# Graph attention and expert layers on one core: weights split a stage ahead, scores by a product of the weights, masks kept in DRAM

## The chip, the core and the metric

The kernel runs on one core of a Trainium2 chip. The metric is the time of one execution in device microseconds. Engines are named as in the profile: PE is TensorE's matmul, PEld its weight load, DVE is VectorE, ACT is ScalarE, POOL is GpSimd, SP is SyncE, which issues most DMAs. L12 is line 12 of the kernel.

## What is computed

A matrix x of 1354 nodes by 256 features and a 0/1 adjacency `adj` (1354 x 1354) go through four graph layers with a feed-forward layer behind each; every layer normalises its input and adds its result to x (the reference, cut; `ln` is the normalisation without parameters):

```python
x = x + gnn0(ln(x), adj);  x = x + nibbles(ln(x))
# second graph layer
h = x @ edge_w
e = where(adj > 0, h @ h.T, -9e15)
att = softmax(x @ node_w, axis=0) * softmax(e, axis=1)
out = adj * att @ (x @ weight) + bias
# third graph layer
s1, s2 = (h @ W[:256]) @ a_w, (h @ W[256:]) @ a_w
e = s1[:, None] + s2[None, :] + a_b
e = where(e >= 0, e, 0.2 * e)
e = where(adj > 0, e, -9e15)
out = softmax(e, axis=1) @ (h @ fc_w + fc_b)
# fourth graph layer, twice, with W_stack[0] and W_stack[1]
Wh, Ws = split(x @ W, 2)
a = softmax(Wh @ Ws.T) * adj
x = leaky_relu(a @ Wh + x, 0.01)
```

The second and third feed-forward layers send each row to the best two of 8 experts; the fourth is a shared and a routed gated layer.

## The kernel before

**Stages.** The program is a chain of stages, each a graph layer or a feed-forward layer, the fourth graph layer in two halves, `L3a` and `L3b`. Each engine has its own program, written out in order; between stages stands `stage_end` (L368), so work of a stage starts when the one before has ended, and semaphores order the rest. The 1354 rows are 11 tiles of 128 (the last of 74 valid rows), the 256 features KD = 2 blocks. x is kept in SBUF as `resid`.

**Products in three parts.** An fp32 operand is split: ScalarE copies it to `_hi` in fp32r, VectorE subtracts that to give `_lo`. `product` (L561) then issues three matmuls, and so the profile's lines L563, L564 and L565 are most of TensorE's work:

```python
eng.matmul(o, lhs[0], rhs[0], start=start, stop=False)
eng.matmul(o, lhs[0], rhs[1], start=False, stop=False)
return eng.matmul(o, lhs[1], rhs[0], start=False, stop=stop)
```

**A graph layer, first part.** VectorE normalises the eleven rows (`norm_vector`, L586). Then comes a list of items (`graph_items`, L374) that goes through a ring of four PSUM banks: TensorE makes item k, ScalarE copies its high part, VectorE takes the low part, and TensorE may use the bank again. The items are: transposes of pairs of rows (`turn`, L608), after the second of them the splitting of the weights (`weights`, no TensorE work: ScalarE copies `w_raw` to `w_hi`, VectorE makes `w_lo`), the features q (and in the fourth layer the keys k: 6 items each, of KD halves and 3 column chunks), the 11 value tiles, and in the third layer the three chunks of the neighbour scores s2. The weights are loaded by SP at the start of the stage (`load_weights`, L1024). In the third layer VectorE first makes the attention vectors from `attn_raw` (L827) and their replicas over the partitions (`rep_hi`, `rep_lo`), which TensorE multiplies with the turned x to get s2 in every partition.

**A graph layer, row loop.** For row tile r: scores of 1354 columns (TensorE, three groups; in the third layer VectorE, L895, from s2 and from a copy scaled by 0.2 that ScalarE makes, L783), mask and row maximum (VectorE: `front` in the second and fourth layer, `edge_mask` L902 and `masked_max` L909/L910 in the third), exponent (ScalarE, L788), in the second and fourth layer the product with the adjacency row (GpSimd, L1015), transposes in three groups (TensorE, L683), split of these (`hi` on ScalarE, L797; `lo` on VectorE, L938), product with the values (`mix`), and `back` (VectorE, L948), which scales and adds to `resid`. The turned groups of row r are handled LAG = 2 steps behind its scores. In the second layer GpSimd adds the bias to `resid` (L1008) before its first product with the adjacency. SP loads the adjacency rows into three buffers (`load_adjacency`, L1058) and, in between, the first expert weights of the next stage.

**Expert layers.** `moe_tensor`, `moe_scalar`, `moe_vector` step through 29 slots of 128 rows, and a slot's result is stored by an indirect DMA. At the end SP waits for the results, loads them back in row order (`load_results`, L1402), and VectorE adds them to `resid` (L1775, L1780).

## Time and profile before

| what | value |
|---|---|
| time, median of 3 runs | 1330.51 us (1329.96 to 1335.22) |
| time of the profiled execution | 1331.97 us |
| its span | 1330.3 us |
| PE, PEld busy | 1108.4 us (83%), 961.7 us (72%) |
| DVE, ACT, POOL busy | 818.1 (61%), 563.9 (42%), 296.2 (22%) |
| chain that ended last | PE 65%, issue 12%, DVE 11%, DMA 7% |

The page tells which engine is busy over the whole span; what a change is worth is read from its stage. The trace, cut where one stage ends and the next begins (us; busy time of each engine; PEclk is the granted TensorE clock, 1.00 being 2.4 GHz and 0.50 the lower level, 1.2 GHz):

| stage | from, to | length | PE | DVE | ACT | POOL | PEclk |
|---|---|---|---|---|---|---|---|
| first graph layer | 0, 54.9 | 54.9 | 39.31 | 44.98 | 9.86 | 11.49 | 1.00 |
| nibble layer | 54.9, 81.0 | 26.1 | 8.89 | 20.65 | 5.20 | 6.21 | 0.68 |
| second graph layer | 81.0, 214.7 | 133.7 | 120.62 | 81.25 | 48.30 | 40.94 | 0.95 |
| second expert layer | 214.7, 499.8 | 285.1 | 237.74 | 177.42 | 167.99 | 67.86 | 0.91 |
| third graph layer | 499.8, 608.5 | 108.7 | 79.39 | 93.19 | 60.42 | 0.27 | 0.87 |
| third expert layer | 608.5, 841.8 | 233.3 | 187.11 | 143.71 | 113.15 | 58.93 | 0.88 |
| fourth graph layer, first half | 841.8, 978.6 | 136.8 | 127.12 | 72.49 | 49.61 | 32.23 | 0.96 |
| fourth graph layer, second half | 978.6, 1119.7 | 141.1 | 127.26 | 81.61 | 53.62 | 32.32 | 0.98 |
| last layer | 1119.7, 1330.3 | 210.6 | 180.97 | 102.78 | 55.73 | 45.97 | 0.93 |

How to read a row of a timeline in the section of rows: when an instruction started, how long it took, its engine, line, operation and tiles, and in brackets how long the engine had been idle before it and what ended that idle time.

### The profile page before, as it was taken

What the parts mean: (1) busy time and instruction counts of PE and PEld (TensorE: products, weight loads), DVE (VectorE), ACT (ScalarE), POOL (GpSimd) and SP (SyncE); (2) the same over time, 40 slices, a digit from 0 to 9 for tenths busy, and PEclk for the clock granted to TensorE, in tenths of its full rate; (3) what the DMA queues carried; (4) which work ended last, traced back from release to release, by engine and by line L of the source; (5) the groups of instructions that cost most, each with busy time, mean ns of one, the idle gap of its engine ahead of it and who ended that gap; (6) DMA issues with size and microseconds to landing.
All of it is one profiled execution on the core that took longest, in us unless ns stands there. A gap on an engine that the chain in (4) does not pass through costs nothing.

```text
span 1330.3 us, 20391 instructions
## 1 busy us (share of the span) xinstructions
PE 1108.4 (83%) x6592; PEld 961.7 (72%) x6624; DVE 818.1 (61%) x1787; ACT 563.9 (42%) x921; POOL 296.2 (22%) x266
## 2 busy tenths in 40 slices
PE   5669996499999935786599996599979995878998
PEld 4558996388888824776377774489968995768886
DVE  7866665666666647994666663745454577564433
ACT  1134333377677724662455563443333342444110
POOL 2142331132232200000133331013301332151011
PEclk9869998699999977896799999699999998898999
DMA  8323604511011123716111112212122312031010
GB/s 284 102 84 148 232 34 138 178 36 35 32 37 34 32 92 129 280 34 212 48 44 43 47 44 88 102 42 85 34 79 87 130 54 98 3 111 38 25 33 28
DMA packets 56525, 113.61 MB, mean 85 GB/s; under 512 B 8724, under 2 KB 39362, under 8 KB 55688
## 3 DMA queue, kind: packets, MB, share of 16 engines
q1 hardware_dynamic: 45960, 90.05, 19.4%
q0 software_dynamic: 7648, 19.77, 4.7%
q10 hardware_dynamic: 2848, 2.88, 0.6%
q8 instruction: 41, 0.67, 0.2%
q14 instruction: 28, 0.23, 0.1%
HBM read 94.40 MB, written 18.29 MB: 85 GB/s over the span
## 4 chain that ended last, share of the span: by engine, by line
PE 65%; issue 12%; DVE 11%; DMA 7%; POOL 2%; ACT 2%; SPq 0%; DVEq 0%; POOLq 0%; another core or an unknown queue 0%; ACTq 0%
PE psum L563 15%; PE psum L565 14%; PE psum L564 14%; PE psum L1500 7%; PE psum L683 3%; PE psum L1483 3%; PE psum L1102 2%; DMA x_rows<-normed 2%; PE psum L1476 1%; DVE pt_lo L938 1%; PE psum L1463 1%; DVE probs L909 1%; DVE probs L895 1%; PE psum L608 1%; DMA adj_rows<-in_adj 1%
## 5 line engine op out<-in xcount | busy, mean ns | idle before, releaser
L1714 DVE TENSOR_TENSOR w_up_lo<-expert_w,w_up_hi 128x1024 fp32r<-128x1024 f32 x116 | 142.0, 1225 | 80.4 <-ACT w_up_hi L1547 76.8
L938 DVE TENSOR_TENSOR pt_lo<-psum,pt_hi 128x512 fp32r<-128x512 f32 x132 | 81.0, 639 | 125.6 <-ACT pt_hi L797 125.5
L1015 POOL TENSOR_TENSOR probs<-probs,adj_rows 128x1354 f32<-128x1354 f32 x33 | 96.0, 2910 | 267.5 <-ACT probs L788 267.5
L797 ACT CAST pt_hi<-psum 128x512 fp32r<-128x512 f32 x132 | 69.3, 551 | 200.1 <-PE psum L683 173.7
L563 PE MATMUL psum<-values_hi,pt_hi 128*128 128x256 f32 x484 | 141.5, 292 | 10.3 <-DVE pt_lo L938 10.3
L1547 ACT CAST w_up_hi<-expert_w 128x1024 fp32r x116 | 121.3, 1048 | 42.9 <-DVE target_row L1704 28.2
L565 PE MATMUL psum<-values_hi,pt_lo 128*128 128x256 f32 x484 | 137.3, 284 | 0.0
L564 PE MATMUL psum<-values_lo,pt_hi 128*128 128x256 f32 x484 | 136.9, 283 | 0.0
L1798 POOL DMA_INDIRECT y_rows<-slot_y,target_row x58 | 57.2, 987 | 269.6 <-DVE slot_y L1741 269.6
L1500 PE MATMUL psum<-expert_w,ht_rest 128*128 x464 | 110.2, 380 | 0.8 <-ACT ht_rest L1576 0.8
L563 PE MATMUL psum<-w_up_hi,xt_hi 128*128 128x512 f32 x232 | 108.4, 467 | 1.4 <-issue 1.2
L563 PEld LDWEIGHTS psum<-values_hi,pt_hi 128*128 128x128 f32 x484 | 92.2, 190 | 11.6 <-issue 11.6
L608 PE MATMUL psum<-ident,normed 128*128 128x128 f32 x132 | 29.2, 391 | 80.6 <-DVE normed L586 59.8
L1500 PEld LDWEIGHTS psum<-expert_w,ht_rest 128*128 128x128 f32 x464 | 86.8, 192 | 10.8 <-issue 1.0
L564 PEld LDWEIGHTS psum<-values_lo,pt_hi 128*128 128x128 f32 x484 | 92.3, 191 | 0.0
L565 PE MATMUL psum<-w_up_hi,xt_lo 128*128 128x512 f32 x232 | 92.2, 398 | 0.0
L565 PEld LDWEIGHTS psum<-values_hi,pt_lo 128*128 128x128 f32 x484 | 92.2, 191 | 0.0
L564 PE MATMUL psum<-w_up_lo,xt_hi 128*128 128x512 f32 x232 | 91.7, 395 | 0.0
L683 PE MATMUL psum<-ident,probs 128*128 128x128 f32 x484 | 68.9, 282 | 24.1 <-ACT probs L788 18.9
L608 PEld LDWEIGHTS psum<-ident,normed 128*128 128x128 f32 x132 | 23.7, 209 | 84.7 <-issue 66.0
L1794 POOL DMA_INDIRECT slot_x<-x_rows,source_row x58 | 65.2, 1125 | 83.2 <-DVE source_row L1702 62.0
L683 PEld LDWEIGHTS psum<-ident,probs 128*128 128x128 f32 x484 | 56.5, 145 | 27.1 <-ACT probs L788 13.8
...
## 6 DMA issues: line engine op xcount, KB each, us to landing
adj_rows<-in_adj SPq DMA_DIRECT2D x40, 677.0 KB, 4.5
...
adj_t_rows<-in_adj_t SPq DMA_DIRECT2D x10, 677.0 KB, 8.1
...
```

The source lines that it names most:

```text
L563: eng.matmul(o, lhs[0], rhs[0], start=start, stop=False)
L564: eng.matmul(o, lhs[0], rhs[1], start=False, stop=False)
L565: return eng.matmul(o, lhs[1], rhs[0], start=False, stop=stop)
L608: ins = pe.transpose(psum[:, k % RING, kb * 256 + j * P:kb * 256 + (j + 1) * P], normed[:, i + j, kb * P:(kb + 1) * P], ident[:])
L683: ins = pe.transpose(psum[:, turn_bank(x, n_), j * P:(j + 1) * P], probs[:, r % NPROB, cols], ident[:])
L797: a.copy(pt_hi[:, n_ % NPT, 0:w_], psum[:, turn_bank(x, n_), 0:w_]).then_inc(s.pt_hi_ready, 1)
L938: v.tensor_tensor(pt_lo[:, n_ % NPT, 0:w_ * P], psum[:, turn_bank(x, n_), 0:w_ * P], pt_hi[:, n_ % NPT, 0:w_ * P].bitcast(F32), ALU.subtra ...
L1015: ins = p.tensor_tensor(probs[:, r % NPROB, 0:N], probs[:, r % NPROB, 0:N], adj_rows[:, r % NADJ, :], ALU.mult)
L1500: pe.matmul(o, ht_rest[:, (b - split) * P:(b - split + 1) * P], one(down[x][:, e, b, :]), start=b == 0, stop=False)
L1547: a.copy(up_hi_of[x][parity][:, :, cols], up_w[:, e, :, cols].rearrange("p o k n -> p (o k) n")).then_inc(s.w_hi, 1)
L1714: v.tensor_tensor(up_lo_of[x][parity][:, :, cols], up_w[:, e, :, cols].rearrange("p o k n -> p (o k) n"), up_hi_of[x][parity][:, :, cols]. ...
L1794: p.indirect_dma_start(slot_x[:, parity, :], None, x_rows, bass.IndirectOffsetOnAxis(source_row[:, k:k + 1], 0)).then_inc(s.x_loaded[parit ...
```

## The change

1. **Weights a stage ahead.** `load_weights` of a graph layer now runs in the stage before it, on SP, and so does the split (`weights_hi` on ScalarE, `weights_lo` on VectorE): the second layer's in the nibble stage, the third's (with `attention_weights`) and the fourth's first half's at the end of the expert layer before, the second half's inside the first half's row loop. The first three adjacency or mask rows are loaded ahead too. In SBUF the buffers of the later layers move so that these weights have a place of their own.
2. **Fourth layer's scores.** (x Wh)(x Ws)^T is made as (x G) x^T with G = Wh Ws^T. G is made once per half by four plain matmuls (`gram_tensor`) from transposed weights that the host passes in, and split. q = x G, the keys are the turned x itself, and the six key items go.
3. **Third layer.** The second layer's mask rows (bf16) are stored to DRAM and the third loads them in place of the adjacency. Leaky relu is one VectorE operation, max(s2 + 0.8 s1, 0.2 s2), whose row has the same softmax as before, since 0.2 s1 is the same in a whole row; ScalarE's scaled copy goes. GpSimd adds the bias to `resid`, and not VectorE to the values. The first two rows' masked maxima stand between the value tiles, and the row loop has an order of its own.
4. **Normalising.** In the graph layers but the last half, four rows are normalised ahead, and then two before each pair's split.

The diff, cut to its core:

```diff
             items = [("turn", i) for i in range(0, TILES, 2)]
-            items.insert(2, ("weights",))
             if layer in ("L1_gnn", "L3a", "L3b"):
-                items += [("features", "q", mb, c) for c in range(3) for mb in range(KD)]
-            if layer in ("L3a", "L3b"):
-                items += [("features", "k", mb, c) for c in range(3) for mb in range(KD)]
-            items += [("values", t) for t in range(TILES)]
+                items += [("features", mb, c) for c in range(3) for mb in range(KD)]
             if layer == "L2_gnn":
                 items += [("s2", c) for c in range(3)]
+            items += [("values", t) for t in range(TILES)]
             return items
...
+        def norm_row(v, t, dst):
+            v.tensor_scalar(dst[:, t, 0:D], resid[:, t, :], mean_var[:, t, 0:1], rstd[:, t:t + 1],
+                            ALU.subtract, ALU.mult).then_inc(rows_normed, 1)
+
...
+        def attention_weights(v):
+            s, b = gs, gb["L2_gnn"]
...
+                    to = w_raw[:, kb, D:D + 1] if half == 0 else attn_w[:, 1, kb:kb + 1]
+                    ins = v.tensor_tensor_reduce(a_prod[:, half, kb, :], attn_raw[:, half, kb, :], a_row[:], 1.0, 0.0,
+                                                 ALU.mult, ALU.add, to)
+            vstep(v, ins)
+            for kb in range(KD):
+                vstep(v, v.tensor_scalar(rep_hi[:, kb, :], ones[:], attn_w[:, 1, kb:kb + 1], None, ALU.mult))
+                ins = v.scalar_tensor_tensor(rep_lo[:, kb, :], ones[:], attn_w[:, 1, kb:kb + 1],
+                                             rep_hi[:, kb, :].bitcast(F32), ALU.mult, ALU.subtract)
+            ins.then_inc(s.w_step, 1)
+
+        def weights_hi(a, x):
+            s, b = gs, gb[x]
+            a.wait_ge(s.w_loaded, b["w_loaded"] + 16 * w_dmas[x])
+            if x in ("L1_gnn", "L2_gnn"):
+                a.wait_ge(s.cleared, b["cleared"] + 1)
+            if x == "L2_gnn":
+                a.wait_ge(s.w_step, prepared(x, "attn"))
+            a.copy(w_hi[:, :, 0:w_cols[x]], w_raw[:, :, 0:w_cols[x]]).then_inc(s.w_step, 1)
+
+        def weights_lo(v, x):
+            v.wait_ge(gs.w_step, prepared(x, "hi"))
+            v.tensor_tensor(w_lo[:, :, 0:w_cols[x]], w_raw[:, :, 0:w_cols[x]], w_hi[:, :, 0:w_cols[x]].bitcast(F32),
+                            ALU.subtract).then_inc(gs.w_step, 1)
...
+        def gram_tensor(pe, x):
+            pe.wait_ge(gs.w_step, prepared(x, "lo"))
+            for half in range(KD):
+                for kb in range(KD):
+                    ins = pe.matmul(psum[:, GRAM_BANK, half * D:(half + 1) * D], w_turned[:, 0, kb, half * P:(half + 1) * P],
+                                    w_turned[:, 1, kb, :], start=kb == 0, stop=kb == KD - 1)
+            ins.then_inc(gs.w_step, 1)
...
+        def gram_hi(a, x):
+            a.wait_ge(gs.w_step, prepared(x, "gram"))
+            a.copy(w_hi[:, :, D:2 * D], psum[:, GRAM_BANK, :].rearrange("p (k n) -> p k n", k=KD)).then_inc(gs.w_step, 1)
...
+        def gram_lo(v, x):
+            v.wait_ge(gs.w_step, prepared(x, "gram_hi"))
+            v.tensor_tensor(w_lo[:, :, D:2 * D], psum[:, GRAM_BANK, :].rearrange("p (k n) -> p k n", k=KD),
+                            w_hi[:, :, D:2 * D].bitcast(F32), ALU.subtract).then_inc(gs.w_step, 1)
...
+                if it[0] != "turn" and items[k - 1][0] == "turn":
+                    pe.wait_ge(s.w_step, prepared(x, PREPARED[x][-1]))
...
-            keys = pairs(k_hi, k_lo) if x in ("L3a", "L3b") else q
...
+            early = {7: [lambda: exp(0)], 10: [lambda: exp(1)]} if x == "L2_gnn" else {}
...
+            for r in range(TILES if x == "L2_gnn" else 0):
+                for c in range(NG):
+                    hi(r, c)
+                if r + 2 < TILES:
+                    exp(r + 2)
+            for i in range(0 if x == "L2_gnn" else TILES + LAG):
...
+                if x == "L3a" and i == 5:
+                    weights_hi(a, "L3b")
...
+            if x == "L3a":
+                gram_hi(a, "L3b")
...
+                pr, mk = probs[:, r % NPROB, 0:N], mask_rows[:, r % NADJ, :]
+                if r >= NPROB:
+                    v.wait_ge(s.turned, b["turned"] + (r - NPROB + 1) * NG)
...
+                v.wait_ge(s.item_done, b["item_done"] + where[("values", r)] + 1)
+                vstep(v, v.scalar_tensor_tensor(pr, s2_row[:], s1[:, r:r + 1], s2_fifth[:], ALU.add, ALU.max))
+                v.wait_ge(s.adj_loaded[r % NADJ], b["adj_loaded"][r % NADJ] + 16 * (r // NADJ + 1))
+                vstep(v, v.tensor_tensor_reduce(pr, pr, mk, 1.0, LOWEST, ALU.add, ALU.max, chunk_max[:, r, 0:1]))
+                v.tensor_scalar(neg_max[:, r:r + 1], chunk_max[:, r, 0:1], -1.0, None, ALU.mult).then_inc(s.max_ready, 1)
+
...
+                mb = mask_bias[:, r % NMASK, :]
                 if x == "L1_gnn":
                     v.wait_ge(s.adj_loaded[r % NADJ], b["adj_loaded"][r % NADJ] + 16 * (r // NADJ + 1))
-                    vstep(v, v.tensor_scalar(mb, ad, 0.0, NEG_BIG, ALU.is_le, ALU.mult))
+                    if r >= NMASK:
+                        v.wait_ge(s.mask_stored[r % NMASK], 16 * (r // NMASK))
+                    v.tensor_scalar(mb, ad, 0.0, NEG_BIG, ALU.is_le, ALU.mult).then_inc(s.row_prepared, 1)
+                    v.wait_ge(s.row_prepared, b["row_prepared"] + r + 1)
...
-            for i in range(TILES + LAG + 1):
+            for r in range(TILES if x == "L2_gnn" else 0):
+                lo(r, 0)
+                if r + 2 < TILES:
+                    masked_max(r + 2)
+                lo(r, 1)
+                lo(r, 2)
+                if r >= 1:
+                    back(r - 1)
+                if r >= 2:
+                    v.wait_ge(s.mixed_taken, b["mixed_taken"] + r - 1)
+                    row_stats(v, r - 2)
+            if x == "L2_gnn":
+                back(TILES - 1)
+                v.wait_ge(s.mixed_taken, b["mixed_taken"] + TILES - 1)
+                row_stats(v, TILES - 2)
...
+                if x == "L3a" and i == 7:
+                    weights_lo(v, "L3b")
...
+            if x == "L3a":
+                gram_lo(v, "L3b")
...
-            if x == "L1_gnn":
+            if x in ("L1_gnn", "L2_gnn"):
                 p.wait_ge(s.w_loaded, b["w_loaded"] + 16 * w_dmas[x])
-                p.wait_ge(rows_normed, rows_at[x] + TILES)
                 for t in range(TILES):
-                    p.tensor_tensor(resid[:, t, :], resid[:, t, :], bias_row[:], ALU.add)
+                    p.wait_ge(rows_normed, rows_at[x] + t + 1)
+                    ins = p.tensor_tensor(resid[:, t, :], resid[:, t, :], bias_row[:], ALU.add)
+                    if x == "L2_gnn":
+                        ins.then_inc(s.row_prepared, 1)
...
+                put(w_raw[:, :, 0:D], rows(d["L3_gnn_W_stack"][l])[:, :, 0:D])
+                put(w_turned[:], d["w_turned"][:, l])
...
+            if x == "L2_gnn":
+                q.dma_start(mask_rows[0:rows, r % NADJ, :], mask_dram[r * P:r * P + rows, :]).then_inc(s.adj_loaded[r % NADJ], 16)
...
+                q.dma_start(adj_rows[0:rows, r % NADJ, :], d["adj"][r * P:r * P + rows, :]).then_inc(s.adj_loaded[r % NADJ], 16)
...
+            for r in range(NADJ, TILES):
+                if x == "L2_gnn":
...
+                    q.wait_ge(s.probs_ready, b["probs_ready"] + r - NADJ + 1)
+                load_rows(q, x, r)
+                if x == "L1_gnn":
+                    store_mask(q, r - NADJ)
...
+        def store_mask(q, r):
+            s, b = gs, gb["L1_gnn"]
+            rows = LAST if r == TILES - 1 else P
+            q.wait_ge(s.row_prepared, b["row_prepared"] + r + 1)
+            q.dma_start(mask_dram[r * P:r * P + rows, :], mask_bias[0:rows, r % NMASK, :]).then_inc(s.mask_stored[r % NMASK], 16)
...
+                pe.wait_ge(s.h_kept, begun["h_kept"] + SLOTS * NH_)
+                gram_tensor(pe, "L3a")
...
+            if x == "L1_ffn":
+                attention_weights(v)
+            weights_lo(v, NEXT[x])
+            if x == "L2_ffn":
+                gram_lo(v, "L3a")
...
+                    load_weights(sp, "L1_gnn")
+                    for r in range(NADJ):
+                        load_rows(sp, "L1_gnn", r)
...
+                    if x == "L3a":
+                        sp.wait_ge(gs.probs_ready, gb[x]["probs_ready"] + TILES)
+                        for r in range(NADJ):
+                            load_rows(sp, "L3b", r)
...
+                    sp.wait_ge(ml[x].y_ready, mb[x]["y_ready"] + SLOTS)
+                    load_weights(sp, after)
                     load_results(sp, x)
+                    if after == "L2_gnn":
+                        for i in range(NMASK):
+                            sp.wait_ge(gs.mask_stored[i], 16 * len(range(i, TILES, NMASK)))
+                    for r in range(NADJ):
+                        load_rows(sp, after, r)
```

How the order of instructions moves, at three places.

VectorE, the third layer's row loop, one period (`pt_lo` are the turned groups' low parts, `leaky` ScalarE's scaled copy, `s_132` the row's own score). Before:

```order
L938 TENSOR_TENSOR pt_lo<-psum,pt_hi 128x512 x2
L902 TENSOR_SCALAR mask_bias<-adj_rows 128x1354
L895 SCALAR_TENSOR_TENSOR probs<-s_row,s_132,leaky 128x1354
L938 TENSOR_TENSOR pt_lo<-psum,pt_hi 128x384
L944 RECIPROCAL row_scale<-row_sum 128x1
L948 SCALAR_TENSOR_TENSOR resid<-psum,row_scale,resid 128x256
L909 ISA probs,chunk_max<-probs,mask_bias 128x1354
L909 ISA chunk_max 128x1
L910 TENSOR_SCALAR neg_max<-chunk_max 128x1
L570 BN_STATS stats<-resid 128x6
```

Now:

```order
L959 TENSOR_TENSOR pt_lo<-psum,pt_hi 128x512
L889 SCALAR_TENSOR_TENSOR probs<-s_row,s_132,s_fifth 128x1354
L891 ISA probs,chunk_max<-probs,mask_rows 128x1354
L891 ISA chunk_max 128x1
L892 TENSOR_SCALAR neg_max<-chunk_max 128x1
L959 TENSOR_TENSOR pt_lo<-psum,pt_hi 128x512
L959 TENSOR_TENSOR pt_lo<-psum,pt_hi 128x384
L965 RECIPROCAL row_scale<-row_sum 128x1
L971 SCALAR_TENSOR_TENSOR resid<-psum,row_scale,resid 128x256
L576 BN_STATS stats<-resid 128x6
```

The mask operation is gone, and scores and masked maximum of row r+2 stand together behind the first group of row r.

VectorE, end of the second expert layer. Before (L1741 keeps the last slot's result, L1775 is the first that takes up the loaded results):

```order
L1741 COPY slot_y<-psum 128x256
L1775 SCALAR_TENSOR_TENSOR resid<-gathered,gate,resid 128x256 x4
L1780 TENSOR_TENSOR resid<-resid,gathered 128x1024
```

Now:

```order
L1808 COPY slot_y<-psum 128x256
L646 ISA a_prod,w_raw<-attn_raw,a_row 128x256
...
L650 TENSOR_SCALAR rep_hi<-ones,attn_w 128x128
L651 SCALAR_TENSOR_TENSOR rep_lo<-ones,attn_w,rep_hi 128x128
L666 TENSOR_TENSOR w_lo<-w_raw,w_hi 128x2x258
L1847 SCALAR_TENSOR_TENSOR resid<-gathered,gate,resid 128x256 x4
L1852 TENSOR_TENSOR resid<-resid,gathered 128x1024
```

The attention weights' products, their replicas and the low half of the weights stand between the last slot and the results.

SP, end of the second expert layer, after the change:

```order
L1433 DMA expert_w<-in_L_ffn_W 128x8x256 x8
L1064 DMA w_raw<-in_L_gnn_fc_w 128x2x256
L1064 DMA attn_raw<-in_L_gnn_W 128x4x256
L1064 DMA bias_row<-in_L_gnn_fc_b 128x256
L1064 DMA a_row<-in_L_gnn_a_w 128x256
L1064 DMA ab<-in_L_gnn_a_b 128x1
L1463 DMA gathered<-y_rows 128x4x256 x4
...
L1094 DMA mask_rows<-mask_dram 128x1354 x4
```

Before, the five weight loads stood behind the result loads and the end of the stage; now they stand ahead of the result loads.

## Rows read from the trace of the kernel before

**Rows 1.** Timeline, second graph layer's start: start us, us, instruction [idle before <-releaser]
```profile
90.00 1.46 DVE L861 TENSOR_TENSOR w_lo<-w_raw,w_hi 128x1028 fp32r<-128x1028 f32 x1 [2.42 <-ACT w_hi L754]
...
92.11 0.79 PE L563 MATMUL psum<-turned_hi,w_hi 128*128 128x512 f32 x1
...
88.96 8.64 POOL L1010 TENSOR_TENSOR resid<-resid,bias_row 128x256 f32<-128x256 f32 x11 [7.68 <-DMA bias_row<-in_L_gnn_bias]
```

**Rows 2.** Timeline, fourth layer's start, VectorE and TensorE
```profile
848.28 1.21 DVE L861 TENSOR_TENSOR w_lo<-w_raw,w_hi 128x1024 fp32r<-128x1024 f32 x1
...
850.15 0.79 PE L563 MATMUL psum<-turned_hi,w_hi 128*128 128x512 f32 x1
```

**Rows 3.** Timeline, second layer's row loop, SP and VectorE; page, DMA issues
```profile
125.48 0.34 SPq L1058 DMA_DIRECT2D adj_rows<-in_adj  x1
...
136.99 0.86 DVE L919 TENSOR_SCALAR mask_bias<-adj_rows 128x1354 bf16<-128x1354 f32 x1
...
adj_rows<-in_adj SPq DMA_DIRECT2D x40, 677.0 KB, 4.5
```

**Rows 4.** Timeline, third layer's weights: SP, VectorE, ScalarE
```profile
499.78 0.37 SPq L1024 DMA_DIRECT2D w_raw<-in_L_gnn_fc_w  x1
...
508.19 0.42 DVE L827 CUSTOM_DVE_ANT_0 a_prod<-attn_raw,a_row 128x256 bf16<-128x256 f32 x1 [3.01 <-DMA ab<-in_L_gnn_a_b]
...
511.06 0.62 ACT L754 CAST w_hi<-w_raw 128x516 fp32r<-128x516 f32 x1 [6.40 <-DVE rep_lo L832]
```

**Rows 5.** Timeline, end of the second expert layer, SP and VectorE
```profile
481.89 3.08 SPq L1402 DMA_DIRECT2D gathered<-y_rows  x5
...
487.63 1.67 DVE L1775 SCALAR_TENSOR_TENSOR resid<-gathered,gate,resid 128x256 f32<-128x256 f32 x4 [8.44 <-DMA gathered<-y_rows]
```

**Rows 6.** Timeline, third layer: first value product, first low half
```profile
513.65 0.56 PE L563 MATMUL psum<-w_hi,turned_hi 128*128 128x258 f32 x1
...
536.06 1.28 DVE L938 TENSOR_TENSOR pt_lo<-psum,pt_hi 128x512 fp32r<-128x512 f32 x2
```

**Rows 7.** Timeline, third layer's row loop, VectorE
```profile
589.94 1.27 DVE L938 TENSOR_TENSOR pt_lo<-psum,pt_hi 128x512 fp32r<-128x512 f32 x2
591.12 0.86 DVE L902 TENSOR_SCALAR mask_bias<-adj_rows 128x1354 bf16<-128x1354 f32 x1
591.89 1.62 DVE L895 SCALAR_TENSOR_TENSOR probs<-s_row,s,leaky 128x1354 f32<-128x1354 f32 x1
...
594.50 1.56 DVE L909 CUSTOM_DVE_ANT_0 probs<-probs,mask_bias 128x1354 f32<-128x1354 f32 x1
...
596.50 1.27 DVE L938 TENSOR_TENSOR pt_lo<-psum,pt_hi 128x512 fp32r<-128x512 f32 x2
```

**Rows 8.** The same stretch, ScalarE
```profile
596.28 1.42 ACT L788 ACTIVATE probs<-probs,neg_max 128x1354 f32<-128x1354 f32 x1
```

**Rows 9.** Timeline, end of the third expert layer, TensorE and VectorE
```profile
818.66 1.99 PE L1500 MATMUL psum<-expert_w,ht_rest 128*128 x8 [0.78 <-ACT ht_rest L1576]
...
829.61 1.67 DVE L1775 SCALAR_TENSOR_TENSOR resid<-gathered,gate,resid 128x256 f32<-128x256 f32 x4 [8.39 <-DMA gathered<-y_rows]
```

**Rows 10.** Timeline, fourth layer, first half, TensorE: features, last turn
```profile
859.04 0.39 PE L563 MATMUL psum<-turned_hi,w_hi 128*128 128x512 f32 x1
...
866.71 0.28 PE L563 MATMUL psum<-w_hi,turned_hi 128*128 128x256 f32 x1
...
970.77 1.03 PE L683 MATMUL psum<-ident,probs 128*128 128x128 f32 x8
```

**Rows 11.** Timeline, fourth layer, second half: TensorE, ScalarE
```profile
985.08 0.44 PE L608 MATMUL psum<-ident,normed 128*128 128x128 f32 x2 [3.01 <-DVE w_lo L861]
985.68 0.79 PE L563 MATMUL psum<-turned_hi,w_hi 128*128 128x512 f32 x1 [0.16 <-DVE turned_lo L865]
...
988.64 0.59 ACT L765 CAST q_hi<-psum 128x512 fp32r<-128x512 f32 x1 [2.71 <-PE psum L565]
```

**Rows 12.** Windows: stretch, us, busy us (count) PE PEld DVE ACT POOL, PEclk, DMA share, GB/s
```profile
986.00:988.00 2.00, 2.00 (x6) 1.52 (x6) 1.15 (x3) 0.00 (x0) 0.00 (x0) 0.50 0.49 203
```

296 lines of the change are left out of this document (133 added, 163 removed).

## Prediction

> **What bounds the kernel now.** First the table of stages: in the scored graph layers (the second, and both halves of the fourth) TensorE is busy for nearly the whole row loop, and their slack lies in the first ten microseconds. In the third layer VectorE is busier than TensorE. So three things can pay: the starts of the graph layers, the third layer's row loop, and TensorE work that the fourth no longer does. Then the timelines of each engine at these places, and at the ends of the two expert layers, to which work is moved.
>
> **Second graph layer (stage from 81.0).** Its first feature product starts at 92.11, since VectorE splits the weights, asked for at the stage's start, only at 90.00 [rows 1]. Now they are split a stage earlier. What is left is normalise, transpose, split. The fourth layer shows that without a DMA wait: stage from 841.8, first product at 850.15, so 8.35 us [rows 2]. Stepping the new order (six rows normalised, then two per transposed pair) through the same durations gives 8.15. So the start moves from 92.11 to 89.15: -2.95. GpSimd's eleven bias additions, 8.64 us in all [rows 1], now lie under the normalising. The split of 1028 columns took 1.46 beside them [rows 1], that of 1024 without them 1.21 [rows 2]: a factor of 1.2. On eleven rows of 0.33 us that is 0.7, and most of them lie under the additions: I take +0.5 (bounds 0 and 2). Term: **-2.4**. The Trainium skill, "GPSIMD Engine Reference", section "Key points", says that GpSimd shares its SBUF interfaces with VectorE and contends with its instructions of two SBUF inputs or of a two-port mode; it names no price, and the factor above is the trace's.
>
> The split itself goes to the stage before, where VectorE waits 3.6 us for the first hidden layer: no cost; without that gap 1.5. The stored masks add one DMA of 0.35 MB per row. The store of row 1, say, is issued behind the load at 125.48, and its buffer is needed at 136.99 [rows 3]: 11 us of room. I take 0; a DMA that took longer would cost the rest (rival 3).
>
> **End of the second expert layer.** Five weight loads are now issued when the last product is ready (478.7), and VectorE may not touch the results before it has made the attention weights and the low half. In the old place the loads were issued at 499.78 and had landed at 508.19: 8.4 us. The attention products and replicas took until ScalarE's copy at 511.06, so 2.8, and the copy 0.62 [rows 4]; the low half, 516 columns, takes about half of the 1.46 of [rows 1]. From 478.8 the loads land at 487.2 and VectorE is free at 491.2. It took up the results at 487.63 [rows 5] and then worked without a gap to the stage's end. Term: **+3.5**. Lower bound +0.5: the weights find empty queues and land 3 us sooner. Upper +5.5: the result loads, issued at 481.89 and landed 5.7 later [rows 5], start only behind the weights.
>
> **Third graph layer (stage from 499.8).** First product before: 513.65 [rows 6], 13.85 after the start; now 8.15 as above. The products for the neighbour scores come first (2.6, 1.4 and 0.9, the first at half clock), then eleven value tiles of 0.72; with two rows' scores slipped in on VectorE the last tile is done 28.2 after the start. TensorE has idled by then, so the first eleven transposes take 2.5, and the first low half starts at 29.9. It was at 536.06, 36.26 after the start [rows 6]: -6.4, and +0.5 for the bias additions, which this layer gets too.
>
> Row loop: the period was 596.50 - 589.94 = 6.56, all VectorE, back to back [rows 7]. The mask operation goes (0.77 from its start to the next one's), which leaves 5.8. But ScalarE's exponent of row r+2 now stands ahead of its copy of row r+1. That ring is: low half 0.60, leaky scores 1.65, masked maximum until the exponent 1.78 (594.50 to 596.28), exponent 1.43, copy and hand-over 0.62 [rows 7, 8] = 6.1. TensorE needs 5.3 per row. So I take 6.1; bounds 5.8 and 6.56. From the first low half to the tenth row's: 60.4 before, 6.6 + 8 x 6.1 = 55.4 now. ScalarE's slope (1.44 per row) falls away off the path. The last 12.0 us stay. Term: -6.4 + 0.5 - 5.0 = **-10.9**.
>
> **End of the third expert layer.** Two loads, ScalarE's copy, VectorE's low half, four products of two plain weight matrices, and their split: landed 825.7, copied 826.3, low half 827.0, products 829.1 (0.5 each at half clock; at full clock eight such take 1.99 [rows 9]), split 830.5. The results were taken up at 829.61 [rows 9]. Term: **+0.9** (0 to 3).
>
> **Fourth layer, first half.** q is now x times the product of both weights and the keys are x itself, so six of twelve feature items fall. They ran from 859.04 to the first value product at 866.71 [rows 10]: -7.67, plain TensorE time. The start gains 0.2. Four plain products for the next half stand ahead of the last row's transposes at 970.77 [rows 10]: +1.0 (four of 0.25; bounds 0 and 2). VectorE's last split lies behind its last row: +0.65. Term: **-6.2**.
>
> **Fourth layer, second half.** The same -7.67. Besides, TensorE waited 3.01 us for the split of the late weights, started its first product at 985.68 and had its result up only at 988.64 [rows 11], since the granted clock had fallen to 0.50 (1.2 GHz) [rows 12]. Now the third pair's split frees the bank at 982.05: -3.6. TensorE's longest gap is then 0.7, so I expect the full clock to hold: -1.9 (bounds 0 and -1.9). Term: **-13.2**.
>
> **Sum.** -2.4 + 3.5 - 10.9 + 0.9 - 6.2 - 13.2 = -28.3. From the profiled execution's 1331.97 that gives 1303.7; this execution lies 1.46 above the median of the runs shown, so against the median of 1330.51 it is **1302.2 us**.
>
> **Rivals.**
> 1. *The third layer keeps its pace, and the clock falls anyway.* For: the ring through ScalarE is only 0.46 shorter than the old period, and hand-overs that no row shows may fill that. Against: ScalarE and TensorE both have more room than before. Price: 9 x 0.46 = 4, plus 1.9: 1308.
> 2. *The weights hold up the results.* In both expert layers they now stand ahead of the results on SP's queue. For: 1 MB and 0.75 MB, and the results are waited for by VectorE. Against: SP has 3 us before it may ask for the results. Price: both upper bounds, 2.0 and 2.1 above my terms, with the upper bound of the additions in two layers (3.0): 1309. The Trainium skill, "DMA: Bandwidth & Descriptors", section "Queues, rings and completion order", says that an engine consumes the descriptors of one ring in order, which is this rival's rule.
> 3. *Slower: the mask buffer becomes the wait.* In the second layer VectorE may write row r's mask only when row r-3's store has landed, and TensorE's score banks wait behind VectorE. Eight rows each pay what the store takes beyond 11 us. 28.3 / 8 = 3.5 us per row cancels all, so a store of 14.5 us; one of 20 us gives 1302 + 8 x 9 = 1374. For: the same queue carries 2 MB of expert weights per row there. Against: the store is issued ahead of them, and loads of twice its size landed in 4.5 [rows 3].
> 4. *More.* The additions cost nothing (-1.0), the weights land sooner (-3.0), the period is 5.85 (-2.0): 1296.
>
> **Chances.** Forecast, within 4 us, 0.45; rival 1 0.17; rival 2 0.15; rival 4 0.15; rival 3 0.03; less than 0.5% either way 0.03; gains outside these cases 0.02. Half a percent (6.7 us) is about what a measurement of this kernel can tell from no change. Faster 0.94, same 0.03, slower 0.03. The range, 1293 to 1312, reaches past rivals 1, 2 and 4 and leaves rival 3 out.
>
> **What would show it.** Stage lengths: second graph layer 131.3 (133.7 before), third 97.8 (108.7), fourth 130.6 and 127.9 (136.8, 141.1), second expert layer 288.6 (285.1), third 234.2 (233.3). In the third layer's loop the copy of row r+1 starts right behind the exponent of row r+2, every 6.1 us. The granted clock stays 1.00 at the start of the last half. I am wrong if the mask operation waits for a DMA from the fourth row on, if the results of an expert layer are taken up over 6 us later than before, or if the third layer's period stays at 6.5.

## The result, and the profile after

The changed kernel takes **1312.19 us** in the median (1308.92 to 1314.31, 4 runs) against 1330.75 for the kernel before (4 runs): a ratio of 0.9852, interval 0.9819 to 0.9885. So it is faster by 1.5%, three times what a measurement of this kernel can tell from no change, and some 10 us slower than the 1302.2 forecast. The ratio times the median before of 1330.51 is 1310.8, inside the range of 1293 to 1312; the raw median lies 0.2 outside it. The profiled execution took 1310.34 us, with a span of 1308.6. The two profiled executions lie 21.6 us apart and the medians 18.6: the profile before is of an execution 1.2 us above its median, the one after of one 1.9 below. So the stages below account for a pair that lies 3 us further apart than the medians.

The page's first lines after the change: span, busy time of each engine, and the chain that ended last by engine.

```profile
span 1308.6 us, 20215 instructions
...
PE 1105.5 (84%) x6536; PEld 955.4 (73%) x6568; DVE 809.1 (62%) x1757; ACT 544.3 (42%) x900; POOL 305.3 (23%) x275
...
PE 58%; issue 17%; DVE 12%; DMA 5%; POOL 4%; ACT 2%; POOLq 0%; SPq 0%; another core or an unknown queue 0%; DVEq 0%; ACTq 0%
```

TensorE's busy time hardly moved (1108.4 before) although twelve feature items fell, and GpSimd's rose by 9. As before, the page does not tell where the time went; the stages do. The trace after, cut at the same places: stretch, length, busy us (instructions) of PE, PEld, DVE, ACT, POOL, then the granted clock, the DMA share and GB/s.

```profile
0.00:54.30 54.30, 39.12 (x202) 33.45 (x203) 44.96 (x113) 9.86 (x24) 11.53 (x47) 1.00 0.69 236
54.30:80.20 25.90, 8.77 (x33) 7.46 (x33) 21.80 (x103) 6.25 (x17) 6.32 (x2) 0.67 0.32 107
80.20:213.70 133.50, 121.56 (x811) 110.96 (x811) 83.10 (x230) 47.59 (x84) 40.41 (x23) 0.95 0.37 131
213.70:501.00 287.30, 237.89 (x1399) 199.57 (x1415) 180.83 (x284) 168.70 (x255) 67.95 (x62) 0.90 0.25 78
501.00:602.00 101.00, 82.43 (x590) 76.06 (x590) 84.49 (x165) 45.66 (x79) 8.36 (x13) 0.87 0.24 89
602.00:836.70 234.70, 191.47 (x944) 150.00 (x959) 145.45 (x245) 114.60 (x170) 58.94 (x61) 0.87 0.28 90
836.70:968.30 131.60, 121.92 (x814) 112.50 (x814) 68.90 (x192) 46.63 (x82) 32.14 (x12) 0.96 0.19 63
968.30:1098.00 129.70, 119.29 (x806) 110.77 (x806) 76.62 (x193) 49.42 (x85) 32.22 (x12) 0.97 0.19 70
```

| stage | before | after | moved | forecast |
|---|---|---|---|---|
| first graph layer and nibble layer | 81.0 | 80.2 | -0.8 | 0 |
| second graph layer | 133.7 | 133.5 | -0.2 | -2.4 |
| second expert layer | 285.1 | 287.3 | +2.2 | +3.5 |
| third graph layer | 108.7 | 101.0 | -7.7 | -10.9 |
| third expert layer | 233.3 | 234.7 | +1.4 | +0.9 |
| fourth, first half | 136.8 | 131.6 | -5.2 | -6.2 |
| fourth, second half | 141.1 | 129.7 | -11.4 | -13.2 |
| last layer | 210.6 | 210.6 | 0 | 0 |

The spans differ by 21.7 us, the forecast sum was 28.3. Most of the missing 6.6 us lies at the starts of the second and the third graph layer. A stage's length also varies between executions where its instructions are the same: the second expert layer took 287.0 to 290.6 us in the eight profiles, this one and seven of the experiments, that have the same instructions there. So lengths are read here together with the wait that an edit moves. The timeline of the second one after the change (start, length, engine, line, operation, tiles, and the idle time before):

```profile
81.96 3.68 DVE L593 TENSOR_SCALAR normed<-resid,mean_var,rstd 128x256 f32<-128x256 f32 x6
...
82.52 4.39 POOL L1045 TENSOR_TENSOR resid<-resid,bias_row 128x256 f32<-128x256 f32 x6 [2.06 <-DVE normed L593]
...
91.01 0.78 PE L569 MATMUL psum<-turned_hi,w_hi 128*128 128x512 f32 x1
```

Six rows take 3.68 us here, 0.61 each, and GpSimd adds the bias to the same rows beside them. In the fourth layer, where GpSimd adds nothing, the same six take 2.03:

```profile
838.40 2.03 DVE L593 TENSOR_SCALAR normed<-resid,mean_var,rstd 128x256 f32<-128x256 f32 x6
...
844.66 0.78 PE L569 MATMUL psum<-turned_hi,w_hi 128*128 128x512 f32 x1
```

So the first feature product starts 10.8 us after the stage's start in the second layer and 8.0 after it in the fourth, where 8.15 had been stepped out.

The end of the second expert layer after the change: GpSimd's last store of results, SP's loads, VectorE.

```profile
478.50 0.97 POOL L1870 DMA_INDIRECT y_rows<-slot_y,target_row  x1 [7.34 <-DVE slot_y L1808]
...
477.79 0.37 SPq L1064 DMA_DIRECT2D w_raw<-in_L_gnn_fc_w  x1
...
479.73 0.43 SPq L1064 DMA_DIRECT2D ab<-in_L_gnn_a_b  x1
483.12 2.99 SPq L1463 DMA_DIRECT2D gathered<-y_rows  x5
...
484.36 0.42 DVE L646 CUSTOM_DVE_ANT_0 a_prod<-attn_raw,a_row 128x256 bf16<-128x256 f32 x1 [6.14 <-DMA ab<-in_L_gnn_a_b]
...
488.80 1.67 DVE L1847 SCALAR_TENSOR_TENSOR resid<-gathered,gate,resid 128x256 f32<-128x256 f32 x4 [0.21 <-DMA gathered<-y_rows]
```

The work on the attention weights fell into a wait: VectorE was through with it 0.21 us before the results landed. But SP, which waits for the last store before it issues the result loads, issued them 3.65 us after that store's issue had ended (479.47 to 483.12). Before, these were 1.45 us: GpSimd's last store ran from 479.47 to 480.44, and the loads went out at 481.89 [rows 5]. From the last slot's copy to the stage's end it took 21.0 us before and 23.2 now, and all that lies ahead of that copy 263.9 in both: the whole 2.2 us of the stage lie in this tail.

The third layer, from the last value tiles to the first low half, and one period of its row loop. VectorE, TensorE; then ScalarE and VectorE:

```profile
529.13 1.62 DVE L889 SCALAR_TENSOR_TENSOR probs<-s_row,s,s_fifth 128x1354 f32<-128x1354 f32 x1
...
532.59 0.42 DVE L916 TENSOR_TENSOR values_lo<-psum,values_hi 128x256 fp32r<-128x256 f32 x1
...
535.36 0.69 DVE L959 TENSOR_TENSOR pt_lo<-psum,pt_hi 128x512 fp32r<-128x512 f32 x1 [1.89 <-ACT pt_hi L848]
...
533.52 4.61 PE L748 MATMUL psum<-ident,probs 128*128 128x128 f32 x22 [4.56 <-DVE values_lo L916]
...
588.12 1.43 ACT L819 ACTIVATE probs<-probs,neg_max 128x1354 f32<-128x1354 f32 x1 [2.14 <-DVE neg_max L892]
...
589.54 0.56 ACT L848 CAST pt_hi<-psum 128x512 fp32r<-128x512 f32 x1
...
590.14 0.69 DVE L959 TENSOR_TENSOR pt_lo<-psum,pt_hi 128x512 fp32r<-128x512 f32 x1
```

The copy stands right behind the exponent and the low half right behind the copy, every 6.09 us: the ring of the forecast. The first low half, with which the loop begins, came 34.4 us after the stage's start, though (36.3 before [rows 6], 30.4 in the forecast with its 0.5 for the additions). TensorE idled 4.56 us until two value tiles' low halves were done, which stood behind the second row's scores and maximum.

The product of the two weights, at half clock in the third expert layer and at full clock in the fourth layer's first half:

```profile
819.52 3.75 PE L675 MATMUL psum<-w_turned 128*128 128x256 f32 x8 [6.19 <-DVE w_lo L666]
...
958.16 1.89 PE L675 MATMUL psum<-w_turned 128*128 128x256 f32 x8
```

The source has four matmuls, the profile counts eight instructions, and 3.75 and 1.89 us are nearly twice the 2.1 and 1.0 that the forecast had.

### The profile page after: what moved, and what is told of

Read it like the earlier page. It is cut to its first block, busy times and chain, and to the rows that moved or that the text cites. A ratio compares the mean times of both kernels' runs of the same rounds, so it can differ in the third digit from the quotient of the medians.

```text
span 1308.6 us, 20215 instructions
## 1 busy us (share of the span) xinstructions
PE 1105.5 (84%) x6536; PEld 955.4 (73%) x6568; DVE 809.1 (62%) x1757; ACT 544.3 (42%) x900; POOL 305.3 (23%) x275
## 4 chain that ended last, share of the span: by engine, by line
PE 58%; issue 17%; DVE 12%; DMA 5%; POOL 4%; ACT 2%; POOLq 0%; SPq 0%; another core or an unknown queue 0%; DVEq 0%; ACTq 0%
PE psum L569 13%; PE psum L571 12%; PE psum L570 12%; PE psum L1561 7%; PE psum L1544 3%; POOL probs L1052 3%; PE psum L748 2%; PE psum L1159 2%; DMA x_rows<-normed 2%; PE psum L1537 1%; DVE probs L889 1%; DVE probs L891 1%; DVE normed L593 1%; PE psum L1524 1%; DVE stats L576 1%
## 5 line engine op out<-in xcount | busy, mean ns | idle before, releaser
L1561 PEld LDWEIGHTS psum<-expert_w,ht_rest 128*128 128x128 f32 x464 | 86.8, 192 | 10.8 <-issue 1.0
L620 PE MATMUL psum<-ident,normed 128*128 128x128 f32 x132 | 32.0, 394 | 66.1 <-DVE normed L593 58.9
L819 ACT ACTIVATE probs<-probs,neg_max 128x1354 f32<-128x1354 f32 x44 | 63.0, 1431 | 49.3 <-DVE neg_max L953 25.0
```

The lines of the kernel that those rows point to most:

```text
L819: a.activation(probs[:, r % NPROB, 0:N], probs[:, r % NPROB, 0:N], ACT.Exp, bias=neg_max[:, r:r + 1], accum_out=row_sum[:, r:r + 1]).then_ ...
L1561: pe.matmul(o, ht_rest[:, (b - split) * P:(b - split + 1) * P], one(down[x][:, e, b, :]), start=b == 0, stop=False)
```

## The experiments

All are edits to the changed kernel; where one builds on another, the text says so. The totals are of single executions, with the kernel before on the same chip in brackets; only the last two kernels were run five times. Where one edit moves 2 us, the reading is the wait that it moves and its stage's length in the profile, since the total also holds what the other stages do.

### GpSimd's additions behind the normalising

```diff
                 p.wait_ge(s.w_loaded, b["w_loaded"] + 16 * w_dmas[x])
+                p.wait_ge(rows_normed, rows_at[x] + TILES)
                 for t in range(TILES):
-                    p.wait_ge(rows_normed, rows_at[x] + t + 1)
```

> Edit: GpSimd's bias additions wait until all eleven rows are normalised, in the second and third graph layer. Theory (the additions slow VectorE's normalising while they run beside it, 0.61 us a row in place of the 0.33 of the fourth layer): rows back to 0.33, first feature product 8.0 to 8.5 us after the stage's start in place of 10.8, second graph layer 133.5 -> 130.5 to 131.5, third 101.0 -> 98 to 99, about 5 us in all. Rival (the slow part is the hand-over in the new interleaved order, the additions are not its cause): rows stay at 0.6, nothing is won. Second rival (the contention only moves): the low halves of the turned pairs and of q lengthen beside the additions by as much, 0 to 1 us won per layer.

1304.56 us (1329.10 before). Second graph layer 130.7, third 97.5 (98 to 99 expected). The second layer's timeline:

```profile
82.76 2.03 DVE L593 TENSOR_SCALAR normed<-resid,mean_var,rstd 128x256 f32<-128x256 f32 x6
...
91.17 0.69 DVE L905 TENSOR_TENSOR q_lo<-psum,q_hi 128x512 fp32r<-128x512 f32 x1 [1.03 <-ACT q_hi L832]
...
88.70 7.70 POOL L1045 TENSOR_TENSOR resid<-resid,bias_row 128x256 f32<-128x256 f32 x11 [7.44 <-DVE normed L593]
```

Rows are back at 0.34 us, and the additions (0.70 each) now lie beside low halves that read PSUM. These did not lengthen: q_lo takes 0.69, as before. So the contention is real: it costs 2.8 us in the second layer, which is all of the missing gain there (forecast 131.3), and 3.5 us in the third (forecast 97.8), where the first low half now comes 30.9 us after the stage's start in place of 34.4. Both rivals fall. The Trainium skill, "SBUF — State Buffer", section "SBUF: two separate sides", says that VectorE and GpSimd share one port pair as an exclusive lock, and that VectorE needs it in a two-port mode or with two SBUF inputs. The trace fits that: 0.61 against 0.34 for a row read from SBUF and written there, no change for an operation with one input in PSUM. Whether the normalising runs in a two-port mode, and whether an instruction waits for a whole one of the other engine, no run here shows.

### The second row's maximum behind the last value tile

```diff
-            early = {5: [lambda: masked_max(0)], 8: [lambda: masked_max(1)]} if x == "L2_gnn" else {}
+            early = {5: [lambda: masked_max(0)], 10: [lambda: masked_max(1)]} if x == "L2_gnn" else {}
```

> Edit: the second row's scores and masked maximum stand behind the last value tile (ten), not behind tile eight, on VectorE. Theory (the row loop starts late because the last two value tiles wait 3.4 us behind that maximum, and TensorE with them): first transposes of the loop 3 us earlier, first low half 34.4 us after the stage's start -> 32 to 33, third graph layer 101.0 -> 99.0 to 99.7. Rival (VectorE's own work sets the start, its order does not matter): first low half within 0.5 us of before and the stage at 101.

1313.70 us (1329.10). Third graph layer 101.1, first low half 34.5 after its start: the rival's numbers. TensorE, ScalarE:

```profile
530.95 2.61 PE L748 MATMUL psum<-ident,probs 128*128 128x128 f32 x11 [1.19 <-DVE values_lo L916]
...
534.26 1.42 ACT L819 ACTIVATE probs<-probs,neg_max 128x1354 f32<-128x1354 f32 x1 [4.10 <-DVE neg_max L892]
...
535.68 1.43 ACT L848 CAST pt_hi<-psum 128x512 fp32r<-128x512 f32 x3
```

The transposes did come sooner after the stage's start (29.1 us against 32.5), but their copy waited on ScalarE behind the second row's exponent, until 535.68. One wait had been taken away, and the next one of the same chain ended at the same time.

### That row's exponent behind the copies, too

```diff
-            early = {7: [lambda: exp(0)], 10: [lambda: exp(1)]} if x == "L2_gnn" else {}
+            early = {7: [lambda: exp(0)]} if x == "L2_gnn" else {}
...
                 for c in range(NG):
                     hi(r, c)
+                if r == 0:
+                    exp(1)
```

> Edit: as the run with the second row's maximum behind the last value tile, and on ScalarE that row's exponent stands behind the three copies of the first row's transposes, not ahead of them. In that run TensorE began the transposes 1.8 us sooner, but the first copy waited behind the exponent until 1.4 us later. Theory (that exponent was the next wait in the same chain): first low half 34.4 -> 32.0 to 32.8 us after the stage's start, third graph layer 101.0 -> 99.0 to 99.8. Rival (VectorE's sum up to the third row's maximum, or the second row's later exponent, sets it all the same): first low half earlier, but the first mixed row and the stage within 0.5 us of before.

1311.02 us (1334.88). Third graph layer 99.3, with the edit of the run before in it. The first low half starts 31.4 us after the stage's start (504.8), 3.0 us sooner, of which 1.7 are left at the stage's end:

```profile
534.10 0.59 ACT L848 CAST pt_hi<-psum 128x512 fp32r<-128x512 f32 x1 [2.15 <-PE psum L748]
...
536.27 1.42 ACT L819 ACTIVATE probs<-probs,neg_max 128x1354 f32<-128x1354 f32 x1 [0.20 <-DVE neg_max L894]
...
536.16 0.69 DVE L961 TENSOR_TENSOR pt_lo<-psum,pt_hi 128x512 fp32r<-128x512 f32 x1
```

So the order of these two steps on two engines is worth 1.7 us, and the first edit alone was worth nothing (101.1). The second edit alone was not run. These 1.7 us come on top of the additions' 3.5; both together are more than the 3.2 that the third layer misses.

### The copy of the next row ahead of the exponent

```diff
-                for c in range(NG):
+                for c in range(0 if r == 0 else 1, NG):
                     hi(r, c)
+                if r + 1 < TILES:
+                    hi(r + 1, 0)
                 if r + 2 < TILES:
                     exp(r + 2)
```

> Edit: in the third layer's row loop ScalarE copies the first group of row r+1 before the exponent of row r+2, not behind it. Theory (the period of 6.09 us is the ring low half, scores, maximum, exponent, copy, as predicted, and VectorE alone needs 5.7): period 5.68 to 5.8, third graph layer 101.0 -> 98.2 to 98.9. Rival (TensorE or the three buffers of turned groups bound the loop at nearly the same place): the copy waits for its buffer, period 6.0 or more, stage above 100.3.

1313.29 us (1334.88). Third graph layer 98.7. The period is 5.92, not the 5.7 expected. ScalarE's copy still waits 2.15 us for TensorE, but that is not what bounds the loop: in the later rows VectorE has no idle time in front of any operation. ScalarE, VectorE:

```profile
550.93 0.59 ACT L848 CAST pt_hi<-psum 128x512 fp32r<-128x512 f32 x1 [2.15 <-PE psum L571]
...
575.69 0.42 DVE L576 BATCH_NORM_STATS2 stats<-resid 128x6 f32<-128x256 f32 x1
576.02 0.68 DVE L961 TENSOR_TENSOR pt_lo<-psum,pt_hi 128x512 fp32r<-128x512 f32 x1
...
581.94 0.68 DVE L961 TENSOR_TENSOR pt_lo<-psum,pt_hi 128x512 fp32r<-128x512 f32 x1
```

The ring through ScalarE was what bound the loop, as forecast; without it VectorE's own work binds, and that is 5.92 us per row, where the prediction had 5.8 and the expectation 5.7. The total did not fall: the third expert layer took 236.0 in this run and the last layer 216.1 (234.7 and 210.6 in the profile after), which the edit does not touch.

### The mask computed in the third layer again

```diff
-                q.dma_start(mask_rows[0:rows, r % NADJ, :], mask_dram[r * P:r * P + rows, :]).then_inc(s.adj_loaded[r % NADJ], 16)
+                q.dma_start(adj_rows[0:rows, r % NADJ, :], d["adj"][r * P:r * P + rows, :]).then_inc(s.adj_loaded[r % NADJ], 16)
...
+                vstep(v, v.tensor_scalar(mk, adj_rows[:, r % NADJ, :], 0.0, NEG_BIG, ALU.is_le, ALU.mult))
                 vstep(v, v.tensor_tensor_reduce(pr, pr, mk, 1.0, LOWEST, ALU.add, ALU.max, chunk_max[:, r, 0:1]))
```

> Edit: the third layer loads the adjacency rows and makes the mask by VectorE's operation again, as the kernel before did, inside the ring between scores and maximum; the second layer still stores its masks. Theory (the stored masks save VectorE's 0.77 us in the ring, and nothing else): period 6.09 -> 6.8 to 6.9, third graph layer 101.0 -> 108.5 to 110.0, second graph layer the same 133.5. Rival (the operation would fit in VectorE's 0.4 us of idle time, or the adjacency's double bytes cost more): period 6.45 to 6.6, or above 7.1.

1324.26 us (1334.88). Third graph layer 110.5, period 6.99, both a little over what was expected; second graph layer 133.7. The operation now costs its start-to-start 0.91 (561.80 to 562.71), a little more than the 0.77 taken:

```profile
561.80 0.87 DVE L891 TENSOR_SCALAR mask_bias<-adj_rows 128x1354 bf16<-128x1354 f32 x1
562.71 1.57 DVE L892 CUSTOM_DVE_ANT_0 probs<-probs,mask_bias 128x1354 f32<-128x1354 f32 x1
```

The stored masks are worth 9.5 us in their stage, the largest single piece of the third layer. The period grew by 0.90: VectorE had only 0.17 us of room per period (6.09 less the 5.92 above), not the 0.4 of the expectation, and the operation stands inside the ring.

### The third layer's weights in their own stage again

```diff
                 elif x in gb:
+                    if x == "L2_gnn":
+                        load_weights(sp, x)
                     load_adjacency(sp, x, loads_ahead(sp, x))
...
+                if x == "L2_gnn" and it[0] != "turn" and items[k - 1][0] == "turn":
+                    attention_weights(v)
+                    weights_lo(v, x)
```

> Edit: the third layer's weights are loaded and split in its own stage again, behind the last turned pair on VectorE and ScalarE; all else as in the change. GpSimd's additions wait for the bias, so they no longer stand beside the normalising. Theory (moving these weights ahead costs 2.2 us at the end of the second expert layer through the held-up store, and saves in the third layer 13.0 - 10.8, so it wins nothing as it is): second expert layer 287.2 -> 285.0 to 285.5, third graph layer 101.0 -> 103.0 to 104.5. Rival (the early weights pay for themselves): third graph layer 105 or more.

1317.28 us (1334.88). Second expert layer 284.9, as expected; third graph layer 107.1, which is the rival's case. The reason is the first experiment's contention in another place: GpSimd's additions, which wait for the bias row, now stand beside the attention products. VectorE and GpSimd:

```profile
509.28 0.93 DVE L646 CUSTOM_DVE_ANT_0 a_prod<-attn_raw,a_row 128x256 bf16<-128x256 f32 x1
...
512.64 0.71 DVE L651 SCALAR_TENSOR_TENSOR rep_lo<-ones,attn_w,rep_hi 128x128 fp32r<-128x128 f32 x1
...
506.24 8.37 POOL L1052 TENSOR_TENSOR resid<-resid,bias_row 128x256 f32<-128x256 f32 x11 [6.64 <-DMA ab<-in_L_gnn_a_b]
```

A product with two SBUF inputs takes 0.93 in place of 0.42, a replica 0.71 in place of 0.35, and the first s2 product starts 17.0 us after the stage's start. The tail of the second expert layer took 20.9 us here, with the result loads 1.49 us behind the store, against 23.2 after the change. Over both stages the early weights are worth 101.0 + 287.3 against 107.1 + 284.9: 3.7 us. The additions beside the attention products are part of that; late weights with the additions moved out of their way were not run.

### Results loaded ahead of the weights

```diff
-                    load_weights(sp, after)
                     load_results(sp, x)
+                    load_weights(sp, after)
...
+                if x == "L1_ffn" and c == 1:
+                    attention_weights(v)
```

> Edit: at the end of the second expert layer the loads of the results stand ahead of the weights' on SP, and VectorE makes the attention weights behind the second group of results. Theory (the 1 MB of weight loads hold up the last slot's indirect store, so that SP sees it land 3.65 us after its issue ended, 1.45 before the change; VectorE's place in the order cost nothing, its work fell into the wait): result loads issued 1.45 us after that store, results taken up 9.0 us after the last slot's copy in place of 11.0, but the 3.5 us of attention work are now on the path: stage 287.3 -> 288.3 to 289.5. Rival (the store lands late for another reason, or the loads are held by the ring's order): result loads still 3.6 us behind the store, stage 290.5 or more.

1310.15 us (1329.10). The result loads go out 1.50 us after the store's issue ended (479.85 to 481.35), and the results are taken up 8.9 us after the last slot's copy (11.0 in the profile after, 8.9 before). GpSimd, SP, VectorE:

```profile
478.88 0.97 POOL L1874 DMA_INDIRECT y_rows<-slot_y,target_row  x1 [7.35 <-DVE slot_y L1810]
...
481.35 3.01 SPq L1463 DMA_DIRECT2D gathered<-y_rows  x5
...
487.08 1.67 DVE L1847 SCALAR_TENSOR_TENSOR resid<-gathered,gate,resid 128x256 f32<-128x256 f32 x4 [8.47 <-DMA gathered<-y_rows]
...
498.42 0.42 DVE L646 CUSTOM_DVE_ANT_0 a_prod<-attn_raw,a_row 128x256 bf16<-128x256 f32 x1 [2.60 <-DMA ab<-in_L_gnn_a_b]
```

That the weight loads hold up the store is shown; by what mechanism is not. The stage took 291.1, more than expected, since the weights now land last and VectorE waits 2.60 us for them. From the last slot's copy to the stage's end it took 27.1 us, where the eight profiles with the weights first have 23.1 to 24.2: in this tail the weights belong ahead of the results, as the change has it.

### The weights' product in TensorE's gaps

```diff
-                if x == "L3a" and i == TILES:
-                    pe.wait_ge(s.scores_free, b["scores_free"] + NG * TILES)
-                    gram_tensor(pe, "L3b")
...
                     turn(r, 1)
+                if x == "L3a" and i >= TILES:
+                    gram_tensor(pe, "L3b", [i - TILES])
```

In the third expert layer the product no longer waits for the low half of the weights, either.

> Edit: the product of the two weights for the last half is issued in two halves, each where TensorE waits for VectorE's low part after the last transposes of rows ten and eleven (gaps of 1.36 and 1.05 us), not between these rows; the one in the third expert layer no longer waits for the weights' low half. Theory (this product costs 1.9 us on the path, eight passes where I had counted four, and nothing else changed there): interval between the last two full rows 8.16 -> 6.4 to 6.7, first half of the fourth layer 131.6 -> 129.8 to 130.2; third expert layer 234.7 -> 234.0 to 234.4. Rival (the last rows are longer because of the adjacency loads for the next half or another wait): the interval stays at 8.0 or more.

1308.63 us (1329.10). The interval between the last two rows' final transposes is 6.41 (8.15 after the change, 6.42 before), the first half took 129.8; third expert layer 234.1. TensorE:

```profile
954.15 1.03 PE L677 MATMUL psum<-w_turned 128*128 128x256 f32 x4
955.67 0.36 PE L569 MATMUL psum<-values_hi,pt_hi 128*128 128x256 f32 x1 [0.49 <-DVE pt_lo L961]
960.87 1.03 PE L677 MATMUL psum<-w_turned 128*128 128x256 f32 x4
962.09 0.36 PE L569 MATMUL psum<-values_hi,pt_hi 128*128 128x256 f32 x1 [0.19 <-DVE pt_lo L961]
```

Each half fits into a wait that was there, so the product costs nothing in this half; the rival falls. The interval is what shows it: the half's length alone would not, since it was 129.7 to 129.8 in three runs without this edit (results first, exponent late, copy first), in which the clock rose earlier and the first value product came 15.6 us after the stage's start and not 17.4. In the third expert layer the results are taken up 10.5 us after the last slot's copy, 11.2 after the change. At the start of the last half, on the other hand, the granted clock was 0.83 over the first 10 us (1.00 after the change), and the first value product came 11.8 us after that start in place of 11.2.

### All orders together

> Edit: the orders of the runs before in one kernel: GpSimd's additions behind the normalising, the weights' product in TensorE's gaps, the second row's maximum and exponent late, ScalarE's copy of the first group ahead of the exponent. Theory (the four are independent): second graph layer 130.7, third 101.0 - 3.5 - 1.7 - 2.4 = 93.4 (92.8 to 95), third expert layer 234.1, fourth layer's first half 129.9 (less 1.9 where the clock rises early), all else as in the change: 12 to 14 us under it, 1297 to 1300 us, 0.975 to 0.978 of the kernel before. Rival (the clock takes part of it back, since TensorE idles more in the third layer): some stages behind it 2 us longer, 1301 to 1304.

The edits of the experiments on the additions, on the second row's maximum and exponent, on the copy and on the weights' product, in one kernel: **1299.88 us** (1298.06 to 1303.06, 5 runs) against 1334.95 (9 runs), ratio 0.9740, interval 0.9719 to 0.9762. The interval lies wholly under that of the change. Second graph layer 130.7, third 93.0 (93.4 expected), first half of the fourth 129.8, so the gains add up. The total came out at the top of the expected 1297 to 1300, with the third expert layer 1.1 over its expected 234.1 and the last layer 1.8 over the 210.6 after.

### Three of the five weight loads earlier

```diff
+                    if after == "L2_gnn":
+                        load_small(sp)
                     sp.wait_ge(ml[x].y_ready, mb[x]["y_ready"] + SLOTS)
                     load_weights(sp, after)
```

> Edit: as the run above, and the bias row, the attention row and its bias (three of the five weight loads, 0.26 of 1.0 MB) are loaded before the last slot of the second expert layer. Theory (what holds up the last indirect store is the bytes and descriptors of loads issued just ahead of it): the result loads are issued 0.5 to 1.0 us earlier behind that store, second expert layer 287.2 -> 286.2 to 286.8. Rival (the two large loads alone do the holding up, the small ones come behind the store anyway): the delay and the stage stay as they are, within 0.3 us.

1299.04 us (1295.72 to 1300.40, 5 runs), ratio 0.9731, interval 0.9710 to 0.9751: not to be told from the run above. The result loads went out 3.10 us behind the store, against 4.42 in the run above and 3.55 to 4.42 in the eight profiles with all five loads there, so the rival, no change within 0.3 us, falls. The second expert layer was 288.2 long, and in those eight it was 287.0 to 290.6, so the stage cannot show a microsecond; from the last slot's copy to the stage's end it took 22.8 us against 24.0 in the run above and 23.1 to 24.2 in the eight. Which of bytes and descriptors does the holding up stays open.

## Why the prediction came out as it did

**Right.** Faster, by way of the three things named: the starts, the third layer's row loop, the feature items. The ring in that loop: 6.1 forecast, 6.09 measured, and taking the copy out of it (5.92) and putting the mask into it (6.99) moved it as a ring would. The feature items: first value product 17.4 us after the stage's start against 24.9 before [rows 10], -7.5 of the 7.67 + 0.2. The mask store as a new wait (rival 3, 0.03): none of the second layer's eleven mask operations has idle time in front of it, and its row period is 8.77 before and after.

**Second graph layer, -2.4 forecast, -0.2 measured.** The mechanism was named, and its size was wrong: the step that failed is "a factor of 1.2 ... I take +0.5 (bounds 0 and 2)". The factor came from the one row that stood beside the additions, a split [rows 1, 2], and I carried it over to normalising rows. The rows take 0.61 against 0.33, a factor of 1.8, on all eleven: +3.1, outside the bounds, and the same again in the third layer. Without the additions beside them the stage is 130.7, under the forecast 131.3.

**Third graph layer, -10.9 forecast, -7.7 measured.** "With two rows' scores slipped in on VectorE the last tile is done 28.2 after the start": it was 32.5, since TensorE goes on to the loop at 533.52. Nearly all of that is the additions: with them behind the normalising it is 29.0, and the first low half comes at 30.9, where the forecast without additions had 29.9. The last 1.0 was not taken apart; the order of the second row's maximum and exponent can hold it, since changing both won 3.0 us at this place. From the first low half on, the stage won 5.8 us (72.4 to 66.6), 0.8 more than forecast. The sum of it: 3.0 for the additions beyond the 0.5 allowed, 1.0 at the loop's start, less the 0.8, makes the missing 3.2.

**End of the second expert layer, +3.5 forecast, +2.2 measured, by another mechanism.** The number is near by luck. The sum had VectorE late because of its own work; that work was hidden, with 0.21 us to spare, since the weights landed earlier than at the stage's start (6.6 us from the first issue, not 8.4). What costs is rival 2's kind of thing, and yet not quite: the weights hold up the last store, and through it the issue of the result loads, by 2.2 us. In the third expert layer it is the same by 1.9 us (815.04 to 818.39, against 1.45), and the weights' product ends just as the results land. There the results were taken up 11.2 us after the last slot's copy, 8.8 before: 2.4 us for the forecast 0.9, since the product took 3.75 and not 2.1 and the loads were held up. That the stage grew by only 1.4 comes from its earlier part, which was 0.9 us shorter in this execution: luck again.

**Fourth layer, first half, -6.2 forecast, -5.2 measured.** "Four of 0.25" was a misreading of [rows 9]: that row has eight instructions in 1.99 us for what the source issues as four matmuls. That makes +1.9 where +1.0 was put, nearly all of what is missing. A plain fp32 matmul of 256 columns stands twice in the profile and takes 0.47, where an fp32r one takes 0.12 (0.36 per product of three). The Trainium skill, "FP8 and Floating Point Precision", section "TensorE Precision Notes", gives true fp32 as four passes through the array; the trace agrees, 0.47 against 0.12.

**Second half, -13.2 forecast, -11.4 measured.** At its start the clock stayed at 1.00, as forecast, and the first feature product came 3.4 us after the stage's start (7.1 before [rows 11]). But thirty microseconds later, when TensorE had waited for VectorE's and GpSimd's first rows, the granted clock fell to the lower level after all. The term had looked for such a fall only at the half's start:

```profile
996.40:998.40 2.00, 0.57 (x5) 0.57 (x6) 0.27 (x3) 0.00 (x0) 1.37 (x1) 1.00 0.00 0
998.40:1000.40 2.00, 2.00 (x9) 1.71 (x8) 1.18 (x2) 1.69 (x3) 0.00 (x0) 0.51 0.85 249
1000.40:1002.40 2.00, 2.00 (x7) 1.61 (x6) 0.20 (x1) 0.89 (x2) 1.03 (x1) 0.64 0.96 376
```

In the run with results first the clock held at 1.00 there in the same program stretch, and the half took 128.2, with the forecast at 127.9. What makes the clock fall in one execution and not in the other stays open.

**The rivals.** Rival 2 (0.15) gave 1309 and came nearest, and that is in part luck. Both things that it names happened, additions that cost more and results held up. But the additions cost 6.3 us in two layers, where its bound allowed 4.0, and the ends of the two expert layers, to which it gave 4.1 us beyond the terms, together lengthened their stages by 0.8 less than the terms. Rival 1 gave 1308, nearly as near: its first half was false (the period fell to 6.09), its second came true in another place, thirty microseconds into the last half. The lesson on chances: I had bounded the additions from 0 to 2 per layer from one row of a different operation.
